# Second pass of an attention kernel: part of the column sums goes from TensorE and VectorE to accumulating DMAs of GpSimd's queue

**Trace summary.** How to read it: one execution, slowest core, us unless ns; L and a number is a source line. 1 busy time by engine, 2 the same in 40 slices (tenths; PEclk the granted TensorE clock), 3 DMA queues, 4 the chain that set the end, 5 groups by cost and what they waited for, 6 DMA issues and landing times.

```text
span 1936.2 us, 27489 instructions; the slowest of 8 cores (1934.3 to 1936.2 us)
## 1 busy us (share of the span) xinstructions
PE 1771.0 (91%) x10214; PEld 887.7 (46%) x10214; DVE 1857.6 (96%) x2167; ACT 1732.0 (89%) x2247; POOL 239.7 (12%) x407
## 2 busy tenths in 40 slices
PE   9999999999999999999999988888888888888887
PEld 6666666654444444444444453333333333333333
DVE  7999999989999999999999989999999999999998
ACT  7898888878888888888888869999999999999998
POOL 3472221000000000000000021111111111111111
PEclk9999999999999999999999999999999999999999
DMA  5000000020000000000000020000000000000000
GB/s 109 1 1 2 1 1 1 1 50 1 1 1 1 1 1 1 2 1 1 1 1 1 1 50 1 1 1 1 1 1 1 1 1 1 1 1 1 0 1 13
DMA packets 12078, 12.40 MB, mean 6 GB/s; under 512 B 504, under 2 KB 10120, under 8 KB 11880
## 3 DMA queue, kind: packets, MB, share of 16 engines
q1 hardware_dynamic: 11944, 10.65, 2.7%
HBM read 2.90 MB, written 0.59 MB: 2 GB/s over the span
## 4 chain that ended last, share of the span: by engine, by line
DVE 31%; PE 13%; ACT 6%; issue 4%; DVEq 0%; ACTq 0%
DVE stat L807 28%; PE ps L428 6%; PE ps L438 5%; ACT ps L717 4%; ACT p_third L717 1%; PE ps L530 1%; DVE stat L839 1%; DVE stat L845 1%; DVE stat L881 1%; DVE z_sb L776 1%; PE ps L443 0%; ACT p L664 0%; PE ps L575 0%; PE ps L513 0%; PE ps L470 0%
## 5 line engine op out<-in xcount | busy, mean ns | idle before, releaser
L807 DVE TENSOR_REDUCE stat<-ps 128x1 f32<-128x1024 f32 x648 | 746.9, 1214 | 11.3 <-PE ps L530 11.1
L664 ACT ACTIVATE p<-ps 128x1536 f32<-128x1536 f32 x432 | 604.5, 1450 | 95.3 <-PE ps L428 88.8
L795 DVE TENSOR_TENSOR psum_p<-p,psum_p 128x1536 f32<-128x1536 f32 (+1 forms) x426 | 661.1, 1616 | 20.2 <-ACT p L664 18.7
L530 PE MATMUL ps<-psd,th 128*128 128x512 f32 x1296 | 472.8, 449 | 138.4 <-ACT ps L717 62.8
L717 ACT ACTIVATE ps<-ps,stat 128x1024 f32<-128x1024 f32 x432 | 470.2, 1088 | 17.4 <-DVE stat L807 17.4
L764 DVE CUSTOM_DVE_ANT_1 absd<-ps,absd 128x920 f32<-128x920 f32 (+1 forms) x360 | 380.4, 1114 | 15.9 <-PE ps L364 13.9
L428 PE MATMUL ps<-th,ph 98*128 98x512 f32 x1296 | 375.2, 422 | 5.2 <-ACT p L664 3.7
L364 PE MATMUL ps<-psd,th 128*128 128x460 f32 (+3 forms) x1440 | 375.3, 399 | 2.8 <-DVE part L764 1.8
L530 PEld LDWEIGHTS ps<-psd,th 128*128 128x128 f32 x1296 | 196.1, 189 | 396.3 <-ACT ps L717 228.8
L618 ACT ACTIVATE absd<-ps 128x920 f32<-128x920 f32 (+1 forms) x360 | 323.8, 939 | 27.0 <-PE ps L364 11.8
L438 PE MATMUL ps<-p,gT 128*32 128x384 f32 x3456 | 334.7, 494 | 2.8 <-ACT z_sb L649 2.0
(11 more groups left out here) (90 smaller groups left out, 605.3 us busy)
## 6 DMA issues: line engine op xcount, KB each, us to landing
psd<-warm SPq DMA_DIRECT2D x3, 1152.0 KB, 14.5
x_sb<-x SPq DMA_DIRECT2D x9, 256.0 KB, 6.4
th<-warm SPq DMA_DIRECT2D x1, 1152.0 KB, 15.3
psd<-qk SPq DMA_DIRECT2D x6, 192.0 KB, 2.9
th<-qk SPq DMA_DIRECT2D x1, 576.0 KB, 6.7
out<-x_sb SPq DMA_DIRECT2D x2, 256.0 KB, 2.2
th<-qk SPq DMA_DIRECT2D x1, 384.0 KB, 4.5
w<-wpack SPq DMA_DIRECT2D x1, 338.0 KB, 9.7
```

Of the source, the lines that this page charges most:

```text
L530: mm = nc.tensor.matmul(buffer(r)[:, c, :], th[:, t * 128:(t + 1) * 128], psd[:, at:at + BANK], start=True, stop=True)
L664: nc.scalar.activation(p0[:, g % P_SLOTS, :], unit(g).rearrange("p a n -> p (a n)"), ACT.Exp)\
L795: nc.vector.tensor_tensor(total, mine, total, ALU.add).then_inc(p_summed, 1)
L807: nc.vector.tensor_reduce(stat[:, t % 2, NM + j:NM + j + 1], buffer(r).rearrange("p a n -> p (a n)"), AX.X, ALU.max, negate=True).then_inc ...
```

**Starting point.**

- median of three runs (lowest to highest): 1939.0 us (1938.61 to 1939.11)
- profiled execution: its time, its span: 1938.0 us, 1936.2 us
- busy over the span: PE 91%, DVE 96%, ACT 89%, POOL 12%
- second pass: first score matmul to the last, started: 411.6 to 1110.4 us
- stretch of 700 to 900 us: busy: PE 198.58, DVE 193.42, ACT 172.69, POOL 0 of 200 us
- granted TensorE clock in that stretch: 1.00
- DMA busy share in that stretch: 0.01

**Task.**

```python
def _L0_conv_ref(x, Wg, bg, Wt, bt, Wp, bp, Wo, bo):
    b, c, h, w = x.shape
    n = h * w
    xf = x.reshape(b, c, n)
    def proj(Wc, bc):
        return jnp.einsum('bcn,oc->bon', xf, Wc) + bc[None, :, None]
    g, theta, phi = proj(Wg, bg), proj(Wt, bt), proj(Wp, bp)
    scores = jnp.einsum('bcn,bcm->bnm', theta, phi)
    att = jax.nn.softmax(scores, axis=-1)
    y = jnp.einsum('bnm,bcm->bcn', att, g)
    o = jnp.einsum('bcn,oc->bon', y, Wo) + bo[None, :, None]
    return o.reshape(b, c, h, w) + x
```

**Change tried.** In each key tile but the first of a third, one of the two halves (half 0 of even tiles, half 1 of odd tiles) has its fourth quarter, 384 of 1,536 columns, summed by a DMA from GpSimd's queue into one of two buffers in `psd`, which is free in this pass: the first DMA of each third and half writes the buffer, the others add to it. VectorE adds the remaining 1,152 columns of such a unit, and 1,536 of the others. The matmuls with ones leave the loop, and `column_sums` adds the buffer by one matmul more for each half. The exponential of unit g+4 also waits for unit g's DMA, and each DMA for the one before on its buffer. The rows that the buffers used are zeroed after the last column sums.

```diff
--- before.py
+++ after.py
@@ -64,8 +64,6 @@
     UW = 3 * BANK
     THIRDS = N // (2 * UW)
     QW = UW // 4
-    QZ = BANK - QW
-    ZE = 4
     P_SLOTS = 4
     TT = T // THIRDS
     B_UNITS = THIRDS * T * 2
@@ -179,6 +177,7 @@
         nm_in = [sem(f"nm_in{k}") for k in range(THIRDS)]
         st_mm, p_exp, p_summed, p_used = sem("st_mm"), sem("p_exp"), sem("p_summed"), sem("p_used")
         y_copied, z_mm, z_copied, z_inv, y_done = (sem(n) for n in ("y_copied", "z_mm", "z_copied", "z_inv", "y_done"))
+        q3_added = [sem(f"q3_added{u}") for u in range(2)]
         wo_mm, x1_done = sem("wo_mm"), sem("x1_done")
         q_zero, qk_mm, qk_hi_done, qk_done, k_in = (sem(n) for n in ("q_zero", "qk_mm", "qk_hi_done", "qk_done", "k_in"))
         q_in = [sem(f"q_in{k}") for k in range(X_SETS)]
@@ -267,9 +266,17 @@
             return dst[0:P3, c * BANK:(c + 1) * BANK], lo, bias
 
 
-        def by_array(g):
-
-            return g % (2 * T) // 2 % ZE == ZE - 1
+        def by_dma(g):
+
+            t, h = divmod(g % (2 * T), 2)
+            return t > 0 and t % 2 == h
+
+        def dma_sums(g):
+
+            return sum(by_dma(k) for k in range(g % 2, g + 1, 2))
+
+        def q3_sums(u):
+            return psd[:, u * QW:(u + 1) * QW].bitcast(F32)
 
         def unit(g):
             return ps[:, 3 * (g % 2):3 * (g % 2) + 3, :]
@@ -320,8 +327,13 @@
 
             sp.wait_ge(s_max, A_UNITS)
             for r in range(D, P3, D):
-                sp.dma_start(psd[r:r + D, :].bitcast(F32).rearrange("p (a n) -> p a n", n=128),
-                             warm[0:D, :].unsqueeze(1).broadcast_to((D, N // 128, 128))).then_inc(q_zero, 16)
+                sp.dma_start(psd[r:r + D, 2 * QW:N].bitcast(F32).rearrange("p (a n) -> p a n", n=128),
+                             warm[0:D, :].unsqueeze(1).broadcast_to((D, (N - 2 * QW) // 128, 128))).then_inc(q_zero, 16)
+
+            sp.wait_ge(z_mm, THIRDS)
+            for r in range(D, K, D):
+                sp.dma_start(psd[r:r + D, 0:2 * QW].bitcast(F32).rearrange("p (a n) -> p a n", n=128),
+                             warm[0:D, :].unsqueeze(1).broadcast_to((D, 2 * QW // 128, 128))).then_inc(q_zero, 16)
             for k in range(X_SETS):
                 sp.wait_ge(qk_done, 4 * (k + 1))
                 move(psd, 0, k * X_SET, (k + 1) * X_SET).then_inc(q_in[k], 16)
@@ -438,11 +450,6 @@
                     mm = nc.tensor.matmul(ps[D * q:D * q + D, 6 + g % 2, 0:QW], gT[:, t * D:(t + 1) * D],
                                           p0[:, g % P_SLOTS, q * QW:(q + 1) * QW],
                                           start=(i < 2), stop=False, skip_group_check=True)
-                if by_array(g):
-                    for q in range(4):
-                        mm = nc.tensor.matmul(ps[D * q:D * q + D, 6 + g % 2, QW:BANK], ones[:, :],
-                                              p0[:, g % P_SLOTS, (q + 1) * QW - QZ:(q + 1) * QW],
-                                              start=False, stop=False, skip_group_check=True)
                 mm.then_inc(p_used, 1)
 
             def column_sums(third):
@@ -450,15 +457,12 @@
                 pe.wait_ge(p_summed, (third + 1) * 2 * T)
                 pe.wait_ge(y_copied, third + 1)
                 for u in range(2):
+                    pe.wait_ge(q3_added[u], 16 * dma_sums((third + 1) * 2 * T - 2 + u))
                     for q in range(4):
-                        nc.tensor.matmul(ps[D * q:D * q + D, 6 + u, QW:BANK], ones[:, :],
-                                         psum_p[:, third % 2, u, q, QW - QZ:QW],
-                                         start=False, stop=True, skip_group_check=True)
-                for u in range(2):
-                    for q in range(4):
-                        mm = nc.tensor.matmul(ps[D * q:D * q + D, 6 + u, 0:QW - QZ], ones[:, :],
-                                              psum_p[:, third % 2, u, q, 0:QW - QZ],
-                                              start=True, stop=True, skip_group_check=True)
+                        mm = nc.tensor.matmul(ps[D * q:D * q + D, 6 + u, 0:QW], ones[:, :], psum_p[:, third % 2, u, q, :],
+                                              start=True, stop=(q < 3), skip_group_check=True)
+                    mm = nc.tensor.matmul(ps[3 * D:4 * D, 6 + u, 0:QW], ones[:, :], q3_sums(u),
+                                          start=False, stop=True, skip_group_check=True)
                 mm.then_inc(z_mm, 1)
 
 
@@ -524,7 +528,7 @@
                 if t == 0 and j in (0, 3, 6):
                     pe.wait_ge(q_in[j // 3], 16 * (3 if j == 0 else 2))
                 if t == 0 and j == 0:
-                    pe.wait_ge(q_zero, 32)
+                    pe.wait_ge(q_zero, 16 * 5)
                 for c in range(2):
                     at = CHUNKS[j][c] * BANK
                     mm = nc.tensor.matmul(buffer(r)[:, c, :], th[:, t * 128:(t + 1) * 128], psd[:, at:at + BANK],
@@ -645,8 +649,7 @@
                 act.wait_ge(z_mm, third + 1)
                 if third:
                     act.wait_ge(y_done, 2 * third)
-                nc.scalar.activation(z_sb[:, :, 0:QW - QZ], ps[:, 6:8, 0:QW - QZ], ACT.Copy)
-                nc.scalar.activation(z_sb[:, :, QW - QZ:QW], ps[:, 6:8, QW:BANK], ACT.Copy).then_inc(z_copied, 1)
+                nc.scalar.activation(z_sb[:, :, :], ps[:, 6:8, 0:QW], ACT.Copy).then_inc(z_copied, 1)
 
             for g in range(B_UNITS):
                 third, i = divmod(g, 2 * T)
@@ -661,6 +664,8 @@
                 if g >= P_SLOTS:
                     act.wait_ge(p_used, g - P_SLOTS + 1)
                     act.wait_ge(p_summed, g - P_SLOTS + 1)
+                    if by_dma(g - P_SLOTS):
+                        act.wait_ge(q3_added[g % 2], 16 * dma_sums(g - P_SLOTS))
                 nc.scalar.activation(p0[:, g % P_SLOTS, :], unit(g).rearrange("p a n -> p (a n)"), ACT.Exp)\
                     .then_inc(p_exp, 1)
             products_out(THIRDS - 1)
@@ -783,9 +788,9 @@
                 if third and i in (4, 6):
                     normalise(third - 1, i // 2 - 2)
                 dve.wait_ge(p_exp, g + 1)
-                n = QW - QZ if by_array(g) else QW
-                mine = p0[:, g % P_SLOTS, :].rearrange("p (q n) -> p q n", q=4)[:, :, 0:n]
-                total = psum_p[:, third % 2, g % 2, :, 0:n]
+                n = 3 if by_dma(g) else 4
+                mine = p0[:, g % P_SLOTS, 0:n * QW].rearrange("p (q n) -> p q n", q=n)
+                total = psum_p[:, third % 2, g % 2, 0:n, :]
                 if i < 2:
                     if third >= 2:
                         dve.wait_ge(z_mm, third - 1)
@@ -931,6 +936,21 @@
             nc.gpsimd.tensor_tensor(tiles, tiles, w[:, W_BG:W_BG + D].unsqueeze(1).broadcast_to((128, T, D)), ALU.add)\
                 .then_inc(g_done, 1)
 
+
+            for g in range(B_UNITS):
+                if by_dma(g):
+                    third, i = divmod(g, 2 * T)
+                    n = dma_sums(g)
+                    pool.wait_ge(p_exp, g + 1)
+                    if n > 1:
+                        pool.wait_ge(q3_added[g % 2], 16 * (n - 1))
+                    source = p0[:, g % P_SLOTS, 3 * QW:4 * QW]
+                    if i // 2 > 2:
+                        nc.gpsimd.dma_start(q3_sums(g % 2), source, accum_op=ALU.add).then_inc(q3_added[g % 2], 16)
+                    else:
+                        if third:
+                            pool.wait_ge(z_mm, third)
+                        nc.gpsimd.dma_start(q3_sums(g % 2), source).then_inc(q3_added[g % 2], 16)
 
             def weigh_v(t):
                 st = stat[:, t % 2, :]
```

**After the run.** Faster: a run takes 0.53% less time than it did.

The changed kernel took 1927.59, 1930.62 and 1927.87 us beside 1938.95 us (median of four runs) for the kernel before: ratio 0.9947, 95% interval 0.9933 to 0.9961, so 10 to 11 us faster. The profiled execution's time is 1927.59 us; its slowest core spans 1925.8 us (1936.2 before), its fastest 1919.4 us. Before, the eight cores lay within 1934.3 to 1936.2 us.

A forecast was written before the change was run, and what follows sets the result against it. VectorE and TensorE together were taken to bound the second pass; 216 tiles at 3.09 us in place of 3.25 save 34 us, about 2 us are given back, making 1907 us, with 1896 to 1975 us holding it 8 times in 10.

The forecast's parts named there:

- After the change a tile takes 3.09 us: Second pass after the change: a key tile (two units) was expected to take 3.09 us in place of 3.25.
- the step from three engines at 3.0 us to 3.09: Second pass after the change: with three engines at 3.0 us a tile, 3.09 us was expected.
- Before the change it takes 3.25 us: Second pass before the change: a key tile takes 3.25 us, from 277 exponentials in 450 us.
- VectorE and TensorE together set the pace: Second pass before the change: both engines together set the pace, busy 193 and 199 of 200 us.
- would then be the limit: Second pass without relief for VectorE: its sums, 12.5 us for four tiles, 3.13 a tile, would be the limit.
- The sums land in time, 4 us estimated: Second pass: a sum by DMA lands in an estimated 4 us, fitting narrowly in about 4.6 us.
- The way to the slower side: Second pass: accumulating DMAs take 5.5 us, adding 49 us, 1988 us; slower by over 0.2% had 0.32.
- About 2 us are given back: Ends of thirds: the wait for the last DMA and the added matmuls cost about 2 us.

**Why the prediction was right in direction and wrong in size.**

The prediction was 1907 us: 216 tiles at 3.09 us in place of 3.25 are 34 us less, and 2 us are given back. The kernel became faster because TensorE set the pace of the second pass, and its matmuls with ones left the loop. Taken out alone, with the columns that they summed left out, they brought the kernel from 1939.6 to 1917.1 us. VectorE relieved alone, by shorter sums with the matmuls with ones kept, gave 1938.4 us, which is nothing. About 22 us were to be had, and 10 to 11 us arrived: the sums by DMA cost about 9 us (1918.7 us without them, 1927.9 with them), 6 of them in one place, and the larger column sums may be the rest.

- **After the change a tile takes 3.09 us: right.** In a steady stretch of 180 us the exponentials' work is 163.16 us at 1.399 us each, which is 3.09 us a tile. But the step from three engines at 3.0 us to 3.09 had no working, so the hit is luck in part: what sets 3.09 us is TensorE's remaining work, which the prediction had not added up (TensorE busy 180 of 180 us, and 17.0 of ScalarE's 17.1 us of idle time ended by its scores).
- **Before the change it takes 3.25 us: mis-sized.** The prediction divided 450 us by the 277 exponentials in it, and that stretch holds two ends of thirds, with their column sums and normalisation; by the same count the kernel after takes 3.16 us (285 exponentials), not 3.09. In a steady stretch it was 3.20 us (157.35 us of work in 180). So the term is 0.11 us a tile, 24 us over the pass, and not 34. Those ends stay after the change, and their time was counted as gain.
- **VectorE and TensorE together set the pace: wrong.** VectorE, busy 193 of 200 us, read like a second limit. With VectorE alone relieved the work from 680 to 860 us stayed at 157.48 us; with TensorE alone relieved it rose to 163.18 us, though VectorE was then busy all 180 us. It just kept up. The prediction's step that without relief it "would then be the limit", at 3.13 us a tile, rested on 1.69 us for a full sum. Back to back a full sum took 1.67 us (182.0 us for 109, with all the sums given to VectorE), and with 35.3 us for 30 sums of 1,024 columns, 1.18 us each, that makes (6 x 1.67 + 2 x 1.18) / 4 = 3.10 us a tile, just TensorE's pace. Only with all the sums given to it, 3.34 us a tile, is VectorE the limit: 1967 us.
- **The sums land in time, 4 us estimated: right, with room.** They landed in 3.0 us in the median, and no engine of the profiled core waited for one between 650 and 1,100 us. The way to the slower side, 5.5 us a landing, came up only at the start of the pass, where the longest took 9.2 us.
- **About 2 us are given back: this step failed.** It was about 11 us (1927.9 against 1917.1 us). The prediction looked for the cost of the DMAs at the ends of thirds and did not ask what else used the DMA engines. The zeroing of `psd` for layer 1 was free as long as nobody waited for a DMA. With the sums it keeps the DMA engines busy from about 418 to 433 us, while the first four sums must land: they took 6.8 us in the median, and ScalarE stood 5.15 us. TensorE, idle for 3 us of it, then came back at half the clock (the last part). Cut into 44 small transfers spread over some 40% of the pass, the zeroing no longer delays them, and the kernel takes 1921.8 us.

In the Trainium skill, the page "DMA: Bandwidth & Descriptors", section "SWDGE vs HWDGE vs iDMA", says that the software queue of GpSimd and the hardware queues feed different internal queues of the same engines, and that an engine goes round-robin between these. The trace agrees in that the engines are shared, 66.8% of their time to the sync engine's queue and 13.3% to GpSimd's from 416 to 434 us; the order within an engine is shown by no run here.

The ends of thirds: ScalarE waits 7.4 us in all for the three column sums after the change and 4.1 us before. It waits the same 7.4 us with the DMAs left out, so this is not the last landing; the longer chain of matmuls, ten of 384 columns, is the likely cause. It may be why the kernel without DMAs (1918.7 us) stays behind the one with TensorE alone relieved (1917.1 us); no run took it by itself. Open stays what the remaining 3 us are between 1921.8 us with the zeroing spread and 1918.7 us with no sums at all: 1.4 us are waits for sums in that kernel, and the rest is not shown. The profiles point at the clock. With the zeroing spread, the three slowest cores (1919.2 to 1919.5 us) had a granted clock of 0.96 from 640 to 680 us and of 0.97 from 860 to 920 us, the stretches with the inner ends of thirds; the two fastest (1913.6 and 1913.9 us) had 1.00 in both. TensorE's idle times behind the first end were the same on a core of either kind (1.18 and 0.39 us; 1.19 and 0.38 us), so why some cores fall is open. With no sums at all, a core with the same 0.96 and 0.97 took 1917.7 us, so at a like clock 1.5 to 1.8 us lie between the two kernels, near the waits for sums; no run tests this.

**What to carry to other kernels.**

Two engines that are both over 95% busy need not both be the limit: relieve each alone and look. Take a pace from a steady stretch, without the ends of a loop, before it is multiplied by the number of turns. And before a DMA gets a consumer that waits, list every other transfer in the same time, above all bulk ones that cost nothing until now: in small pieces, spread out, they stayed harmless here.

**What the runs showed of the hardware that was not expected.**

A DMA that adds to its destination in SBUF took 0.6 us more than one that writes the same 128 x 384 columns from the same queue: 3.0 us from issue to landing against 2.4 us. These are the two lines of GpSimd's DMAs in the kernel after, 440 to 1,110 us, those that add (L949) and those that write (L953), each with its landing times:

```profile
L949 POOL DMA_DIRECT2D psd<-p x204: 845/859/1198, 442.4 to 1102.1; - x102
...
DMA to landing us min/median/max: 3.0/3.0/4.6
```

```profile
L953 POOL DMA_DIRECT2D psd<-p x4: 558/562/570, 654.2 to 886.1; - x4
...
DMA to landing us min/median/max: 2.2/2.4/3.5
```

About 0.3 us of it is GpSimd's own time for the issue (859 against 562 ns). The DMAs did not slow VectorE's sums: from 680 to 860 us one of 1,536 columns took 1,757 ns in the kernel after and as long with the DMAs left out, in this order:

```profile
L800 DVE TENSOR_TENSOR psum_p<-p,psum_p 128x1536 f32<-128x1536 f32 x59 | 103.5, 1757 | 1.0
```

```profile
L797 DVE TENSOR_TENSOR psum_p<-p,psum_p 128x1536 f32<-128x1536 f32 x59 | 103.2, 1757 | 1.3
```

In the Trainium skill, the page "SBUF — State Buffer", section "SBUF: two separate sides", says that a DMA can't be slowed by a compute operation, nor the other way round; these numbers agree. The section names one exception, DMAs from GpSimd's queue while VectorE runs in a mode with two ports, which no run here isolates.

A wait for a DMA was paid twice. Of the changed kernel, on its slowest core: six score matmuls at the start of the pass and six in the steady loop (start, length, and idle time before them), and the engines at the start by 5 us (us, PE, PEld, DVE, ACT, POOL, granted clock, DMA share, GB/s):

```profile
433.29 2.99 PE L440 MATMUL ps<-th,ph 98*128 98x512 f32 x6 [3.12 <-ACT p L669]
...
802.55 1.66 PE L440 MATMUL ps<-th,ph 98*128 98x512 f32 x6
```

```profile
430.00:435.00 5.00, 1.84 (x8) 0.91 (x5) 1.73 (x2) 3.16 (x3) 0.88 (x1) 0.87 0.66 112
435.00:440.00 5.00, 5.00 (x22) 1.95 (x22) 4.31 (x3) 2.54 (x2) 0.85 (x1) 0.50 0.37 61
```

TensorE stood idle for 3.12 us behind ScalarE's wait, and came back at a granted clock of 0.50, the lower of its two levels (1.2 GHz): the six score matmuls took 2.99 us, where six took 1.66 us at 1.00. On each of the eight cores TensorE was idle for 2.5 to 3.4 us there, and its next 16 matmuls with g took 2.79 us, where 16 take 1.50 us at 1.00; only on the two slowest cores (1925.8 and 1925.2 us) were six score matmuls slow throughout as well, and why is open.
